# Decoder layer on one core: routing and experts in one program, with another order of the last tiles

### What is the reference?

```python
N, E, K = 4096, 8, 2                     # tokens, experts, choices; D = 512, H = 2048
cap = ceil(1.2 * N / E)                  # 615 rows for each expert
probs = softmax(x @ Wr + br)
gates, ids = top_k(probs, K)
# an expert keeps its cap largest gates; ties go to the lower token
order = lexsort((-flat_gates, flat_ids))
rank = arange(N * K) - starts[s_ids]
valid = rank < cap
# disp_tok, disp_g: token and gate of each of the E x cap slots
h = silu(x[disp_tok] @ W1[e] + b1[e])    # cap x 2048
out = (h @ W2[e] + b2[e]) * disp_g       # cap x 512
y = zeros(N, D).at[disp_tok].add(out)
```

### What was edited?

The routing's program is merged into the experts' program, under its own tiles; large scratch tiles of the routing lie in buffers that the experts use later. Weight loads of the first expert can so start with the routing, and the low parts of its first weights are made by VectorE within the search rounds. The keys are copied from PSUM to SBUF before the search, one half by ScalarE and one by VectorE. The placement is one pass with a scan over both kinds of gates in bf16. Scatters read a copy of the row numbers. In the last expert the outer products of the last four steps are held back and done row tile by row tile.

```diff
# --- search, VectorE
-            for rd in range(ROUNDS):
-                low = DIG * (ROUNDS - 1 - rd)
-                did(dve.tensor_scalar(cand1[:], cnd[:], low, None, ALU.logical_shift_left))
-                did(dve.tensor_tensor(cand1[:], cand1[:], th1[:], ALU.bitwise_or))
-                did(dve.tensor_scalar(reach[:], psG[:], cand1[:].bitcast(F32), None, ALU.is_ge, ALU.add, accum_out=cnt1[:]))
...
-                did(dve.tensor_scalar(dig[:], psC[:, 0:1], 1.0 / NH, -1.0, ALU.mult, ALU.add))
-                did(dve.tensor_scalar(dig[:], dig[:], low, None, ALU.logical_shift_left))
-                did(dve.tensor_tensor(th1[:], th1[:], dig[:], ALU.bitwise_or))
+            def first_lo(i):
+                (hi_s, lo_s, w, wh, wl) = ((w1_hi, w1_lo, w1, w1_h, w1_l), (w2_hi, w2_lo, w2, w2_h, w2_l))[i // MC]
+                if i % MC == 0:
+                    dve.wait_ge(hi_s, 1)
+                ins = dve.tensor_tensor(wl[0][:, i % MC, :], w[0][:, i % MC, :], f32(wh[0][:, i % MC, :]), ALU.subtract)
+                if i % MC == MC - 1:
+                    ins.then_inc(lo_s, 1)
+            dve.wait_ge(gt_mm, 2)
+            dve.tensor_copy(keys[:, TH * P // 2:], psG[:, TH * P // 2:]).then_inc(key_s, 1)
+            dve.wait_ge(key_s, 2)
+            for rd in range(ROUNDS):
+                low = DIG * (ROUNDS - 1 - rd)
+                did(dve.tensor_scalar(reach, keys, cand1[:].bitcast(F32), None, ALU.is_ge, ALU.add, accum_out=cnt1[:]))
+                dve.sem_inc(cn_s, 1)
+                if rd:
+                    did(dve.tensor_tensor(th1[:], th1[:], dig[:], ALU.bitwise_or))
+                if rd >= 2:
+                    first_lo(rd - 2)
+                dve.wait_ge(pr_mm, rd + 1)
+                did(dve.tensor_scalar(keep1[:], psD, float(cap), None, ALU.is_ge))
+                dve.sem_inc(kp_s, 1)
+                if rd < ROUNDS - 1:
+                    did(dve.tensor_tensor(base[:], th1[:], cnds[:, rd + 1:rd + 2], ALU.bitwise_or))
+                dve.wait_ge(gr_mm, rd + 1)
+                did(dve.tensor_scalar(dig[:], psC[:, 0:1], float(1 << low) / NH, -float(1 << low), ALU.mult, ALU.add))
+                did(dve.tensor_tensor(cand1[:] if rd < ROUNDS - 1 else th1[:], base[:] if rd < ROUNDS - 1 else th1[:], dig[:], ALU.bitwise_or))
# --- placement, VectorE (place(0) and place(1) go) and TensorE
+            dve.tensor_tensor(both[:, 0], gate[:], th, ALU.is_gt).then_inc(pre_s, 1)
+            did(dve.tensor_tensor(both[:, 1], gate[:], th, ALU.is_equal))
...
+            dve.tensor_tensor_scan(upto[:].rearrange("p a e t -> p (a e t)"), within[:].rearrange("p a e t -> p (a e t)"),
+                                   both[:].rearrange("p a e t -> p (a e t)"), 0.0, ALU.mult, ALU.add).then_inc(pre_s, 1)
+            dve.wait_ge(mm_s, 1)
+            did(dve.tensor_copy(cnt[:], psC[:, 0:NE]))
+            did(dve.scalar_tensor_tensor(out=u[:], in0=psA[:, 0], scalar=-FAR, in1=both[:, 0], op0=ALU.add, op1=ALU.mult))
+            did(dve.tensor_tensor(v_[:], psA[:, 1], over_t(cnt[:]), ALU.add))
+            did(dve.scalar_tensor_tensor(out=v_[:], in0=v_[:], scalar=-FAR, in1=both[:, 1], op0=ALU.add, op1=ALU.mult))
+            did(dve.scalar_tensor_tensor(out=pos, in0=v_[:], scalar=FAR, in1=u[:], op0=ALU.add, op1=ALU.add))
...
+            pe.matmul(psA, below_b[:], both[:], start=True, stop=False)
+            pe.matmul(psA, ones_b[:], upto[:], start=False, stop=True)
+            pe.matmul(psC[:, 0:NE], ones_b[:], upto[:, 0, :, T - 1], start=True, stop=True).then_inc(mm_s, 1)
# --- row numbers of the scatters, VectorE and GpSimd
             def lists(e, par):
-                wait(dve, sc, 16 * NT * (e - 1))
                 wait(dve, og_s, NT * (e - 1))
...
+                wait(dve, sc, 16 * NT * e)
+                dve.tensor_copy(to[:], ids[par][:]).then_inc(to_s, 1)
                 for t in range(NT):
-                    dve.wait_ge(o_mm, OM * e + MH - 1 + t + 1)
-                    wait(dve, sc, 16 * NT * e)
+                    dve.wait_ge(o_mm, OM * e + (MH - MC if last(e) else MH - 1) + t + 1)
...
-                    g.indirect_dma_start(out=y, out_offset=bass.IndirectOffsetOnAxis(ap=ids[par][:, t:t + 1], axis=0),
+                    g.indirect_dma_start(out=y, out_offset=bass.IndirectOffsetOnAxis(ap=to[:, t:t + 1], axis=0),
# --- last tiles, TensorE (hidden parts of steps 12 to 15 lie in xgT of the expert before)
+                def outer_held():
+                    pe.wait_ge(w2_lo, CH * e + CH)
+                    for t in range(NT):
+                        for m in range(MH - MC, MH):
+                            if t == 0:
+                                pe.wait_ge(h_lo, MH * e + m + 1)
+                            mm = outer_tile(m, t)
+                        mm.then_inc(o_mm, 1)
...
-                    if m:
+                    if m and not held(e, m - 1):
                         outer(m - 1)
...
-                outer(MH - 1)
+                if last(e):
+                    outer_held()
+                else:
+                    outer(MH - 1)
```

More of the change, by code:

```diff
@@ L1798, in ffn_phase @@
     HT = T // 4
+    OM = MH - 1 + NT
+    W = T * NE
     assert cap % R == 0 and CW >= cap and HALF <= 512
+    DIG = 3
+    ROUNDS = 10
+    NC = 1 << DIG
+    NH = P // (NE * NC)
+    TH = T // NH
+    GRP = NC * NH
+    FAR = R * 10000.0
+    ROUND = 12582912.0
     with ExitStack() as ctx:
@@ L1821, in ffn_phase @@
         b2r = [sb(f"b2r{i}", [R, D]) for i in range(2)]
-        ob = sb("ob", [R, NT, D])
+        ob_p = sb("ob", [P, NT, D])
+        ob = ob_p[0:R]
         psH = [ctx.enter_context(nc.psum_tensor(f"d_psH{i}", [P, 512], F32)) for i in range(2)]
-        psO = [ctx.enter_context(nc.psum_tensor(f"d_psO{i}", [P, 512], F32)) for i in range(NT)]
+        psO_all = ctx.enter_context(nc.psum_tensor("d_psO", [P, NT * 512], F32))
+        psO = [psO_all[:, i * 512:(i + 1) * 512] for i in range(NT)]
         psT = ctx.enter_context(nc.psum_tensor("d_psT", [P, KD, P], F32))
@@ L1856, in first, with held, hidden @@
             return isinstance(e, int) and e == 0
+        def held(e, m):
+            return last(e) and m >= MH - MC
+        def hidden(e, m):
+            if held(e, m):
+                return xgT_h[0][:, m - (MH - MC), :], xgT_l[0][:, m - (MH - MC), :]
+            return h_h[:, m % 2, :], h_l[:, m % 2, :]
         psL = psT[:].rearrange("p k r -> p (k r)")[:, 0:NT * NV]
@@ L1862, in turned, with rb @@
             return (psO[t][:].rearrange("p (k r) -> p k r", k=KD) if first(e) else psT[:])[:, :, 0:R]
+        def rb(name, shape, dt=F32):
+            return ctx.enter_context(nc.sbuf_tensor("c_" + name, shape, dt))
+        te = [P, T, NE]
+        copies = hot[:].rearrange("p t r -> p (t r)").bitcast(F32).rearrange("p (t r) -> p t r", r=P)
+        reach = ob_p[:].rearrange("p t d -> p (t d)")[:, 0:TH * P]
+        rest = xg_p[:].rearrange("p t d -> p (t d)")
+        ex, pb, eq, tmp, sel1, sel2, p2 = (rest[:, i * W:(i + 1) * W].rearrange("p (t e) -> p t e", e=NE) for i in range(7))
@@ new lines, in experts_phase @@
+        pos, slot, res1 = (rest[:, i * W:(i + 1) * W].rearrange("p (e t) -> p e t", e=NE) for i in range(7, 10))
+        m, s, r, g1, g2, i1 = (rb(n, [P, T]) for n in ("m", "s", "r", "g1", "g2", "i1"))
+        gate, u, v_, res2 = (rb(n, [P, NE, T]) for n in ("gate", "u", "v", "res2"))
+        both, upto = rb("both", [P, 2, NE, T], BF16), rb("upto", [P, 2, NE, T], BF16)
+        within = rb("within", [P, 2, NE, T], BF16)
+        ione, iof = rb("ione", [P, NE], I32), rb("iof", [P, NE])
+        tok_a, tok_b = (rb(n, [P, T], I32) for n in ("tok_a", "tok_b"))
@@ new lines, in experts_phase @@
+        thr, hi_i, lo_i = (rb(n, [P, NE], I32) for n in ("thr", "hi_i", "lo_i"))
+        chan, cnd, th1, cand1, dig, base, part_i = (rb(n, [P, 1], I32) for n in ("chan", "cnd", "th1", "cand1", "dig", "base", "part_i"))
+        cnds = rb("cnds", [P, ROUNDS], I32)
+        cnt1, keep1, part_f = (rb(n, [P, 1]) for n in ("cnt1", "keep1", "part_f"))
+        pairs, groups = rb("pairs", [P, P]), rb("groups", [P, P])
+        first_of, digits = rb("first_of", [P, NE]), rb("digits", [P, 2, NE])
+        cnt = rb("cnt", [P, NE])
@@ new lines, in experts_phase, with csem @@
+        ones, ones_b, below = rb("ones", [P, P]), rb("ones_b", [P, P], BF16), rb("below", [P, P])
+        below_b = rb("below_b", [P, P], BF16)
+        psG = psO_all[:, 0:TH * P]
+        keys = copies.rearrange("p t r -> p (t r)")
+        psC, psD = psO[NT - 1][:, 0:2 * NE], psO[NT - 1][:, 2 * NE:2 * NE + 1]
+        psA = psH[0][:].rearrange("p (a e t) -> p a e t", a=2, e=NE)
+        def csem(name):
+            return ctx.enter_context(nc.semaphore("c_" + name))
+        made, val_s = csem("made"), csem("val")
@@ new lines, in _ @@
+            g.memset(pairs[:], 1.0).then_inc(made, 1)
+            g.memset(groups[:], 1.0).then_inc(made, 1)
+            g.memset(first_of[:], 0.0).then_inc(made, 1)
```

(107 more changed lines are left out.)

270 lines of the change are left out of this document (53 added, 217 removed).

### What did one profiled run look like?

How to read it: one execution, slowest core, us unless ns; L and a number is a source line. 1 busy time by engine, 2 the same in 40 slices (tenths; PEclk the granted TensorE clock), 3 DMA queues, 4 the chain that set the end, 5 groups by cost and what they waited for, 6 DMA issues and landing times. The chain is left out here.

```text
span 2761.5 us, 48159 instructions
## 1 busy us (share of the span) xinstructions
PE 2487.2 (90%) x17252; PEld 2197.7 (80%) x17252; DVE 1547.9 (56%) x2560; ACT 1215.0 (44%) x1910; POOL 651.0 (24%) x1038
## 2 busy tenths in 40 slices
PE   5999999999995699999999984279999999999996
PEld 4999999999994577777878763168888888888885
DVE  5788787888874266666656654643343343433431
ACT  6565555665651244444444431034343443434442
POOL 2111111111112345353535332020211202113011
PEclk8999999999996699999999996589999999999998
DMA  3100100101102665656666640142442424333221
GB/s 109 40 26 24 47 24 24 47 24 40 32 18 89 159 172 162 181 160 182 165 179 166 175 119 16 50 119 90 102 107 88 103 92 102 88 107 100 88 56 19
DMA packets 232738, 254.72 MB, mean 92 GB/s; under 512 B 68264, under 2 KB 158376, under 8 KB 232464
## 3 DMA queue, kind: packets, MB, share of 16 engines
q1 hardware_dynamic: 191504, 231.17, 28.5%
q0 software_dynamic: 40960, 20.41, 4.2%
HBM read 182.47 MB, written 68.80 MB: 91 GB/s over the span
## 5 line engine op out<-in xcount | busy, mean ns | idle before, releaser
L320 PE MATMUL a_psP<-a_xnT_h,a_win_l 128*128 128x256 f32 x1024 | 306.7, 300 | 16.4 <-ACT a_zs L554 10.0
L1943 PE MATMUL d_psH<-d_xgT_h,d_w_l 128*128 128x308 f32 x1024 | 315.4, 308 | 3.7 <-ACT d_hf L2046 2.3
L1944 PE MATMUL d_psH<-d_xgT_l,d_w_h 128*128 128x308 f32 x1024 | 311.7, 304 | 0.0
L1945 PE MATMUL d_psH<-d_xgT_h,d_w_h 128*128 128x308 f32 x1024 | 311.4, 304 | 0.0
L2070 DVE TENSOR_TENSOR d_h_l<-d_hf,d_h_h 128x616 fp32r<-128x616 f32 x128 | 102.2, 800 | 371.4 <-ACT d_h_h L2015 371.4
L2046 ACT ACTIVATE d_hf<-d_psH,d_b1c 128x308 f32<-128x308 f32 x256 | 130.7, 518 | 405.3 <-PE d_psH L1945 405.2
L321 PE MATMUL a_psP<-a_xnT_l,a_win_h 128*128 128x256 f32 x1024 | 298.3, 291 | 0.0
L322 PE MATMUL a_psP<-a_xnT_h,a_win_h 128*128 128x256 f32 x1024 | 297.8, 291 | 0.0
L1943 PE MATMUL d_psO<-d_w_h,d_h_l 128*123 128x512 f32 x640 | 253.7, 396 | 8.4 <-DVE d_h_l L2070 8.4
L1934 POOL DMA_INDIRECT out_dram<-d_ob,d_ids x40 | 103.5, 2587 | 646.2 <-ACT d_ob L2063 636.5
L1944 PE MATMUL d_psO<-d_w_l,d_h_h 128*123 128x512 f32 x640 | 253.8, 396 | 0.0
(11 more groups left out here) (324 smaller groups left out, 6203.1 us busy)
## 6 DMA issues: line engine op xcount, KB each, us to landing
d_w<-in_W_dram SPq DMA_DIRECT2D x64, 1024.0 KB, 6.4
b_qst<-qs_d SPq DMA_DIRECT2D x48, 512.0 KB, 6.6
b_kst<-ks_d SPq DMA_DIRECT2D x48, 512.0 KB, 6.6
a_xl<-in_x_dram SPq DMA_DIRECT2D x16, 512.0 KB, 4.2
a_xres<-in_x_dram SPq DMA_DIRECT2D x16, 512.0 KB, 3.6
x_d<-a_xres SPq DMA_DIRECT2D x16, 512.0 KB, 3.1
b_xa<-x_d SPq DMA_DIRECT2D x16, 512.0 KB, 10.4
b_cx<-in_ctxT_dram SPq DMA_DIRECT2D x16, 512.0 KB, 10.2
```

Of the source, the lines that this page charges most:

```text
L320: pe.matmul(out, lo_w, hi_x, start=first, stop=False)
L1943: pe.matmul(out, lo_w, hi_x, start=first, stop=False)
L1944: pe.matmul(out, hi_w, lo_x, start=False, stop=False)
L1945: return pe.matmul(out, hi_w, hi_x, start=False, stop=last_)
```

### How long did it take before?

| | us |
|---|---|
| time, median of 3 runs (lowest, highest) | 2765.44 (2765.21, 2767.04) |
| the profiled execution, own time | 2763.19 |
| its span in the profile | 2761.5 |
| TensorE busy in the span | 2487.2 (90%) |
| VectorE busy in the span | 1547.9 (56%) |
| routing on VectorE, first to last operation | 1698.64 to 1780.98 |
| first to last bias addition of the experts | 1928.29 to 2733.43 and four more |

### Faster or slower?

Run time went down by 1.4%.

The changed kernel takes 2726.88 us (median, 2724.42 to 2733.77), the kernel before 2766.24 us in the same comparison: a ratio of 0.9859, 95% interval 0.9838 to 0.9880. The profiled executions have spans of 2722.8 and 2761.5 us, 38.7 us apart.

A forecast was written before the change was run, and what follows sets the result against it. It took dependent VectorE operations to pace the routing, TensorE to bound the experts and the last scatters the end. Gains of 2.5 + 7.5 + 2.5 + 8 + 10 = 30.5 us gave 2733 us, range 2719 to 2746.

The forecast's parts named there:

- two side figures: Whole kernel: 2724 us if keys in SBUF scan at twice the rate, 2771 us if weight pieces and held tiles cause stalls.
- Search and keys: Routing search: three short operations off the chain, 0.4 us a round, 4 us in ten, less 1.5 us for copying half the keys.
- The chance of one in three: Search pass: keys in SBUF might be scanned at twice the rate, 10 us more gain, 2724 us; chance one in three.
- Placement: Routing, first comparison to last row number: one scan, bf16 matmuls and some eight operations take about 7 us, not 14.5; gain 7.5 us.
- Switch, setup and first gather: Routing into experts: no 2 us switch, half paid back in setup, weights no longer competing with the first gather; 2.5 us together.
- Scatter wait: Experts: TensorE waits 8.4 us in four places for hidden low parts behind the list; nearly all goes, 8 us.
- End: Last expert: finishing by row tile sends four scatters out under matmuls; gain 10 us, after a 1.5 us stall.
- The strongest way to slower: Weight pieces wait for loads inside the search and held tiles starve TensorE, 15 us each over the gains, 2771 us; slower 0.02.

### Why was the prediction right, and which of its terms were off?

The kernel became faster, 2726.9 us against a forecast of 2733 us with a range of 2719 to 2746 us. The main cause, in the profiled runs, is that lists of row numbers no longer wait for the scatter of the expert before (14.4 us less in six expert periods). Behind it come one placement pass in place of two and no program switch behind it (9.9 us), tiles of the last expert finished one after another (8.0 us), a first gather without weight loads beside it (5.8 us) and a shorter search (2.9 us), less 3.6 us given back.

The forecast added 2.5 us for the search, 7.5 for the placement, 2.5 for switch and gather, 8 for the scatter wait and 10 for the end, 30.5 us in all. In the same terms the two traces show 2.4, 8.2, 6.5, 14.4 and 8.3 us, less 2.1 us lost in expert 0: 37.7 us. So the mechanisms were the ones forecast, two terms were 4 and 6.4 us too small, and the number came as close as it did partly because an end put too high and an unforeseen loss offset some of that. The 30.5 us lead to 2733 us from the profiled execution's 2763.2 us; from the median of 2765.4 us it would be 2735 us. Of the two side figures, 10 us below 2733 is 2723 and not 2724 us, and 2771 us does not follow from two losses of 15 us, which would make 2763 us.

- **Search and keys, forecast 4 us less 1.5 us: right.** Ten rounds took 2.9 us less, and the stretch ahead, with the copy of the keys, grew by 0.5 us (0.9 us in eight further traces); without the copy it is 14.8 us, so the copy costs 0.8 to 1.2 us. The chance of one in three that keys in SBUF would be scanned at twice the rate did not come true: the pass takes 2.35 us from SBUF, from PSUM before, and from PSUM in the merged program with the copies removed. The Trainium skill (VectorE: DVE Perf Modes, "The perf-mode tier table") gives `tensor_scalar` on fp32 in SBUF twice the rate. Here that fits the plain 256-element operation of 0.29 us, against 0.43 us with two tensors, and not the pass that also accumulates.
- **Placement, forecast 7.5 us: right.** From the first comparison to the last row number's end it fell from 14.5 to 6.3 us.
- **Switch, setup and first gather, forecast 2.5 us: mis-sized, 6.5 us.** The switch won 1.7 us and the longer setup cost 1.0 us, as forecast. The gather won 5.8 us where about 1.5 us had been put. Before, the first expert's weights were still moving when the row numbers were ready, and further loads went out beside the gather; after, they move during the routing. With the low parts of the weights made behind the first list, in the merged program, the time from row numbers to first issue was 3.6 us and from first issue to first matmul 18.9 us. With the weight loads, too, made to start only when that list is ready, it went to 6.5 and 24.6 us (3.6 and 17.9 us in the changed kernel, 6.2 and 21.0 us before). So moving weights cost both stretches. They delay the rows themselves: in a run in which 2 MB of weights moved beside gather issues of the usual length, the first rows were transposed 9.9 us after the first issue in place of 7.6 us. In the kernel before, with the making of low parts and the loads that wait for it moved behind the gathered rows, it was 8.1 us in place of 12.4 us. A smaller part is VectorE: a gather issue that begins while VectorE subtracts weights takes up to 2.9 us in place of 1.5 us, and with that subtraction moved away in the kernel before one fell from 2.55 to 1.50 us. The Trainium skill (SBUF — State Buffer, "SBUF: two separate sides") says that VectorE operations with two SBUF inputs and GpSimd operations that read SBUF shut each other out of a shared port. These rows agree in one direction: with 0.4, 0.8, 1.2 and 1.5 us of a subtraction left, issues grew by 0.3, 0.65, 1.05 and 1.4 us, while a subtraction that began 0.2 us behind an issue still took its 2.29 us.
- **Scatter wait, forecast 8 us: right in kind, too small.** TensorE's row named 8.4 us of waits, and these were taken for the whole price. With the wait gone alone, in the kernel before, the six periods fell by 14.7 us. The price differs from trace to trace: with the wait put back alone, in the changed kernel, they rose by 11.0 us, and in the kernel before with nothing but the low parts of the first weights moved, a second trace of the old waits, they took 11.7 us more than without; TensorE's row names 8.2 us of waits in both. Start to start of its matmuls, TensorE loses the 14.4 us like this: 9.1 us at the four waits, 2.7 us in fourteen starts that are 0.43 us apart in place of 0.23 us, seven behind the wait of 4.30 us and seven behind one of 1.85 us, and some 2.5 us in starts that are a little longer throughout, whose cause is open. Behind the waits of 1.16 and 1.09 us no start was 0.43 us apart, nor anywhere in that second trace, whose longest wait is 2.30 us. The kernel before, windows of TensorE's busy time (PE first; the granted clock stands behind POOL's), then rows behind that wait:

```profile
2304.00:2309.00 5.00, 1.86 (x14) 1.61 (x12) 0.13 (x2) 1.75 (x3) 0.00 (x0) 1.00 0.16 36
2309.00:2314.00 5.00, 3.84 (x10) 2.96 (x11) 2.98 (x7) 0.00 (x0) 3.20 (x2) 0.66 0.07 5
```

```profile
2310.16 0.49 PE L1943 MATMUL d_psO<-d_w_h,d_h_l 128*123 128x512 f32 x1 [4.30 <-DVE d_h_l L2070]
...
2311.24 0.63 PE L1943 MATMUL d_psO<-d_w_h,d_h_l 128*123 128x512 f32 x1
2311.67 0.63 PE L1944 MATMUL d_psO<-d_w_l,d_h_h 128*123 128x512 f32 x1
```

  A granted clock of 0.66 over 5 us is a mix of the two levels, 1.2 and 2.4 GHz; in the 5 us ahead it was 1.00. Behind the wait of 1.85 us it is 0.66 as well.
- **End, forecast 10 us: too large, 6.6 us.** The step that failed is a reading: the matmul that ends at 2733.4 us was taken for the last of all, and it is the last of the first tile. In the old order tiles became ready 0.7 us apart, as the five bias additions without a gap show (start, length of all five), so the end never lay 28 us behind the last matmul but some 25 us:

```profile
2733.43 3.52 DVE L2151 TENSOR_TENSOR d_ob<-d_psO,d_b2r 123x512 f32<-123x512 f32 x5 [2.10 <-PE d_psO L1945]
```

  In every order tried, the end came 26.9 to 29.0 us after the first tile's bias: 2.4 us to the first issue, five issues at 2.7 to 2.8 us (one gap of 3.1 us), and 10.7 to 12.8 us from the last issue's end to the program's end. So what counts is when the first tile is ready. Whether the issues pace this stretch or the memory work of the scatters behind them, no run separates: the issues came at this pace in every order. Holding four steps brings it 7.3 us forward, counted from the first expert matmul, and the old order put back alone cost 6.6 us; holding two brings it forward by 0.9 us and gains nothing, 0.1 us. The stretch behind the first tile varied by 2 us in traces with the same order, so 6.6 us is known to about 1 us.
- **Given back: 3.6 us**, the 1.0 us of setup and 0.5 us ahead of the search, which the forecast had in its terms, and 2.1 us in expert 0, which it had not. The last is not shown to be the change's: in the first 4 us of expert 0 the granted clock was 1.00 in the trace before and 0.50 after, but with nothing more than the scatters' row numbers changed it was 0.50 as well, and expert 0 took 113.2 us. The cause of this clock is open.

The strongest way to slower, weight pieces that wait for their loads and held tiles that starve TensorE, 15 us each, did not come: a piece cost 0.1 us a round, and one matmul of the held tiles, the first that needs the last hidden part, started 0.3 us later than the pace of its neighbours.

### What carries over to other kernels?

A wait that a profile puts at 8 us can be worth 11 to 15 us: matmuls behind it may run at a lower clock for a while, and that explains a part. So price it by the period of the loop, with against without and in more than one trace, and not by the wait alone. When a chain of issues on one engine ends the program, count from the moment when its first input is ready, and bring that moment forward until inputs come at the pace of the issues; whether holding more steps than four would gain was not tried. Start large loads early enough that they are over before a gather, and look at which further loads the making of low parts releases. Pieces of work put into another chain's waits should be cut to the wait: 0.43 us pieces fitted where 0.69 us pieces cost 0.1 us a round.

### What did the runs show of the hardware?

- The kernel's first gather starts 3.4 to 3.6 us after its row numbers, and 6.2 to 6.5 us after them while weight loads move (4.4 us where the first 4 MB were just over); with one gather issued earlier it is 1.1 us. What GpSimd does in that time the traces do not show.
- Rows of a gather arrive later beside weight loads, also where the issues are no longer: first transposes 9.9 us after the first issue in place of 7.6 us with 2 MB moving and VectorE idle.
- A gather issue that begins while VectorE subtracts two SBUF tensors grows by nearly what is left of the subtraction: 1.50 us became 2.92 us with 1.5 us left.
- A pass of 2048 fp32 keys that accumulates takes 2.35 us from SBUF and from PSUM alike.
- A search round with two pieces of 0.43 us in its waits took 4.38 us, and 4.53 us with none: VectorE's next operation came 0.07 to 0.08 us sooner behind work than behind an idle wait.
- Stages of unchanged code ended up to 12 us apart from trace to trace of this one-core program and its variants, so a gain of 6 us, plain in the trace, was lost in the medians of five runs.
